# A first attention that stores its output unturned, with gathered reciprocals, and a second projection that loads it by quarters

## The diff under test

Attention 1 has no "back" job any more. ScalarE copies the PSUM bank to `OT` as before; four DMAs store its heads' rows as they are, transposed, and one DMA gathers the four rows of sums (4 x 512) into a tile `SU` of 128 x 16. VectorE takes its reciprocal into `RC` later, and another DMA stores it to `recip1` in DRAM. The ring's slots follow the plain job number. In the second projection, SyncE loads the transposed output and, spread over the 16 rows of a head, the reciprocals, each by quarters of 512 tokens; VectorE multiplies the two (`normalise`), for the first round just before use, for later rounds ahead of the values; the product is the projection's stationary operand directly. x is loaded in two halves and the bias added in four pieces, the first projection tiles no longer wait for the weights of the queries, keys and values, and VectorE's loop over rounds is written out.

```diff
@@ attention
-        RC = sb("recip", [P, 4 * GH, 1], F32)
-        OS = sb("out", [P, QH, 4 * GH, HD], F32)
+        SU = sb("sums", [P, QH, 4 * GH], F32)
+        RC = sb("recip", [P, QH, 4 * GH], F32)
...
-            after[KT + 2].append(("back", 0, 0))
-            if not (first and u == 0):
-                after[2].append(("back", -1, 1))
...
@@ attention, sync
-            def store(s, qh, base, n):
-
-                sp.wait_ge(ring_free, base + n + 4)
-                sp.dma_start(OD[s][:, 4 * qh:4 * qh + 4, :],
-                             OS[:, qh, :, :].rearrange("p (t h) d -> p t (h d)", t=4)).then_inc(stored[qh], 16)
+            def store(s, qh):
+
+                sp.wait_ge(otc, s * QH + qh + 2)
+                for h in range(GH):
+                    sp.dma_start(OD[s][HD * h:HD * h + HD, 512 * qh:512 * qh + 512], OT[VS * h:VS * h + HD, qh, :])\
+                      .then_inc(stored[qh], 16)
+                if s > 0:
+                    sp.wait_ge(recips[qh], s)
+                sp.dma_start(SU[:, qh, :], OT[HD:P:VS, qh, :]).then_inc(gathered[qh], 16)
+
+            def store_recips(s, qh):
+
+                sp.wait_ge(recips[qh], s + 1)
+                sp.dma_start(RD[GH * s:GH * s + GH, 512 * qh:512 * qh + 512], RC[:, qh, :]).then_inc(rstored[qh], 16)
...
                     if blk == 4 and not (first and u == 0):
-                        store(s - 1, 1, base, back_number(jobs, u, -1, 1))
+                        store(s - 1, 1)
+                    if blk == 2 and not (first and u == 0):
+                        store_recips(s - 1, 0)
+                    if blk == KT + 2 and not (first and u == 0):
+                        store_recips(s - 1, 1)
                     if blk == KT + 4:
-                        store(s, 0, base, back_number(jobs, u, 0, 0))
+                        store(s, 0)
...
@@ attention, tensor
-                else:
-                    pe.wait_ge(otc, halves + QH * j[1] + j[2] + 2)
-                    for qt in range(4):
-                        mm = nc.tensor.transpose(psR[:, slot, P * qt:P * qt + P],
-                                                 OT[:, j[2], P * qt:P * qt + P], ident[:, :])
...
@@ attention, vector
-                    nc.vector.reciprocal(RC[:, :, :], o[:, :, HD:HD + 1]).then_inc(recips, 1)
-                    dve.wait_ge(recips, half + 1)
-                    dve.wait_ge(stored[qh], steps * 16 + (16 * j[1] + 16))
-                    nc.vector.tensor_tensor(OS[:, qh, :, :], o[:, :, 0:HD], RC[:, :, :].to_broadcast([P, 4 * GH, HD]),
-                                            ALU.mult).then_inc(ring_free, 1)
...
+            def invert(s, qh):
+
+                dve.wait_ge(gathered[qh], 16 * s + 16)
+                if s > 0:
+                    dve.wait_ge(rstored[qh], 16 * s)
+                nc.vector.reciprocal(RC[:, qh, :], SU[:, qh, :]).then_inc(recips[qh], 1)
...
+                    if blk == 7 and s > 0:
+                        invert(s - 1, 1)
+                    if blk == BLK - 1:
+                        invert(s, 0)
...
@@ project, sync
+            def load_attn(j, q):
+                rows = ON.rearrange("(b c p) t -> b p c t", b=B, c=2)
+                heads = RN.rearrange("(b c h o) t -> b c h o t", b=B, c=2, o=1)
+                b, at, of = 2 * j + q // 2, slice(512 * q, 512 * q + 512), slice(512 * (q % 2), 512 * (q % 2) + 512)
+                sp.dma_start(O[:, :, at], rows[bass.ds(b, 1)].rearrange("b p c t -> (b p) c t")[:, :, of])\
+                  .then_inc(oload[q], 16)
+                for c in range(2):
+                    sp.dma_start(RC[:, c, at], heads[bass.ds(b, 1), c].rearrange("b h o t -> (b h) o t")[:, :, of]
+                                 .to_broadcast([NH // 2, HD, 512])).then_inc(oload[q], 16)
+
+            if not first:
+                load_attn(0, 0)
+                sp.dma_start(WP[:], W["proj_w"].rearrange("(c p) n -> p c n", p=CC)).then_inc(pload, 16)
+                sp.dma_start(BP[:, :], W["proj_b"].rearrange("(o n) -> o n", o=1).to_broadcast([P, C]))\
+                  .then_inc(pload, 16)
+                for q in range(1, 4):
+                    load_attn(0, q)
...
@@ project, gpsimd
-                    for b in range(2):
-                        for g in range(NG):
-                            pool.dma_start(O[:, KT * b:KT * b + KT, GH * HD * g:GH * HD * g + GH * HD],
-                                           ON[j * (2 * NG) + (b * NG + g)])\
-                                .then_inc(oload, 16)
-                    pool.dma_start(X[:, :, :], IN[bass.ds(j * PAIR, PAIR), :].rearrange("(t p) c -> p t c", p=P))\
-                        .then_inc(xload, 16)
-
-                    pool.wait_ge(wload, NW)
-                    pool.wait_ge(xload, j * 16 + 16)
-                    nc.gpsimd.tensor_tensor(X[:, :, :], X[:, :, :], BP[:, :].rearrange("p (o c) -> p o c", o=1)
-                                            .to_broadcast([P, NT, C]), ALU.add).then_inc(xb, 1)
+                    for q in range(2):
+                        pool.dma_start(X[:, KT * q:KT * q + KT, :], IN[bass.ds(j * PAIR + L * q, L), :]
+                                       .rearrange("(t p) c -> p t c", p=P)).then_inc(xload[q], 16)
+
+                    pool.wait_ge(pload, 32)
+                    for q in range(4):
+                        pool.wait_ge(xload[q // 2], j * 16 + 16)
+                        x = X[:, 4 * q:4 * q + 4, :]
+                        nc.gpsimd.tensor_tensor(x, x, BP[:, :].rearrange("p (o c) -> p o c", o=1)
+                                                .to_broadcast([P, 4, C]), ALU.add).then_inc(xb, 1)
...
@@ project, tensor
-            def turn_attn(i, j):
...
-                for c in range(2):
-                    mm = nc.tensor.transpose(psQ[0:CC, i % 2, P * c:P * c + P], O[:, i, CC * c:CC * c + CC], ident[:, :])
-                mm.then_inc(otp, 1)
-
-            def proj(i, j):
-                pe.wait_ge(ots, j * NT + i + 3)
+                if i % 4 == 0:
+                    pe.wait_ge(on, j * 4 + (i // 4 + 1))
                 pe.wait_ge(x2, j * NT + i + 1)
                 for c in range(2):
-                    mm = nc.tensor.matmul(PROJ[i % 4][:, 0:C], OTs[:, i % 2, c, :], WP[:, c, :], start=(c == 0), stop=(c == 1))
+                    mm = nc.tensor.matmul(PROJ[i % 4][:, 0:C], O[:, c, P * i:P * i + P], WP[:, c, :], start=(c == 0), stop=(c == 1))
...
@@ project, vector
+            def normalise(j, chunks):
+
+                for q in chunks:
+                    at = slice(512 * q, 512 * q + 512)
+                    dve.wait_ge(oload[q], j * 48 + 48)
+                    nc.vector.tensor_tensor(O[:, :, at], O[:, :, at], RC[:, :, at], ALU.mult).then_inc(on, 1)
...
                 low_half(j, 0)
...
+                if not first and not last:
+                    normalise(j + 1, range(4))
                 dve.wait_ge(vst, j * 96 + 16)
                 for n in range(NT // 2):
...
-                    if first and n == 5:
+                    if n == 5:
                         low_half(j, 1)
...
-                if not first:
-                    low_half(j, 1)
-                else:
+                if first:
```

More of the change, by code:

```diff
@@ L41, in make_identity, with attention @@
                             base=0, pattern=[[-1, P]], channel_multiplier=1).then_inc(done, 1)
-def attention(nc, name, rel, scale, QK, RL, RLH, VN, OD, onehot_dram, head, early=None):
+def attention(nc, name, rel, scale, QK, RL, RLH, VN, OD, onehot_dram, head, RD, early=None):
     QR = (3 if rel else 4) * HD
@@ L99, in attention @@
         cleared = sem("cleared")
-        recips = sem("recips")
         paced = sem("paced")
         stored = [sem(f"stored{i}") for i in range(QH)]
+        gathered = [sem(f"gathered{i}") for i in range(QH)]
+        recips = [sem(f"recips{i}") for i in range(QH)]
+        rstored = [sem(f"rstored{i}") for i in range(QH)]
         TERMS = ((0, 0), (0, 1), (1, 0)) if rel else ((0, 0), (0, 1), (1, 0), (1, 1))
@@ L150, in slot_of @@
             return n % 3
[L152 to L162, removed]
         def rows_number(jobs, u):
@@ L323, in step @@
                         for qh in range(QH):
-                            sp.wait_ge(stored[qh], 16 + 16 * 2 * NG)
+                            sp.wait_ge(stored[qh], 16 * 2 * NG)
                     if early is not None and last and u == 0 and blk in range(6, 12):
@@ L334, in step @@
                 else:
-                    store(s, 1, base, back_number(jobs, u, 0, 1))
+                    store(s, 1)
+                    for qh in range(QH):
+                        store_recips(s, qh)
             for u in range(2):
@@ L344, in _, with job @@
             for qh in range(QH):
-                sp.wait_ge(stored[qh], 16 * STEPS + 16)
+                sp.wait_ge(stored[qh], 64 * STEPS)
+                sp.wait_ge(rstored[qh], 16 * STEPS)
         @block.tensor
         def _(pe):
```

(69 more changed lines are left out.)

84 lines of the change are left out of this document (34 added, 50 removed).

## The computation

```python
# x: (8, 32, 32, 192); 12 heads of 16; L = 1024 tokens an image
x = x + conv_attention(group_norm(x))      # attention 1, relative positions
t = tokens(x)
t = t + attention(layer_norm(t))           # attention 2
t = t + experts(layer_norm(t))             # 16 experts, argmax gate

def conv_attention(v):
    q, k, v = split(v @ qkv_w + qkv_b)
    attn = softmax(q * scale @ k.T + rel_h + rel_w)
    out = attn @ v                         # per head, (1024, 16)
    return out @ proj_w + proj_b           # the 192 x 192 projection
```

## Baseline

| what | of before |
|---|---|
| median of 3 runs | 3056.38 us |
| profiled execution: its own time, its span | 3056.76 us, 3055.1 us |
| busy, PE / DVE / ACT / POOL | 2732.7 / 2344.8 / 1981.4 / 836.7 us |
| stretch 340 to 1370 us (attention 1): PE / DVE / ACT busy | 987.0 / 955.9 / 706.4 us of 1030 |
| stretch 1370 to 1600 us (its last steps, the seam, the second projection) : PE / DVE / ACT busy | 188.5 / 95.1 / 112.4 us of 230 |
| DMA share in these two stretches | 0.48, 0.40 |
| granted clock in these two stretches | 0.98, 0.90 |
| score matmuls' idle time that a load of `relh` rows ended (page, part 5) | 38.3 us |

### Its profile

The page is one execution under the profiler, slowest core; times in us unless marked ns, Lnnn a source line. Parts: engine busy times, 40 slices in busy tenths (PEclk is TensorE's granted clock), DMA queues, the critical chain, the costliest instruction groups (busy, mean ns, idle before and its releaser), DMA issues. The chain is left out here.

```text
span 3055.1 us, 57593 instructions
## 1 busy us (share of the span) xinstructions
PE 2732.7 (89%) x21041; PEld 1057.3 (35%) x21041; DVE 2344.8 (77%) x3737; ACT 1981.4 (65%) x3323; POOL 836.7 (27%) x1362
## 2 busy tenths in 40 slices
PE   5887899999999999998699699999999999987776
PEld 4665122222222222222466322222222222266655
DVE  4554899999999999993255599999999999854222
ACT  2443276766776766767244299999999999945333
POOL 0011333333333333321423111111111111010776
PEclk9777699999999999999799799999999999975999
DMA  5675545445445445442456231111111111140221
GB/s 119 198 226 175 103 97 108 95 95 105 96 95 110 94 96 107 95 89 53 121 147 187 83 90 41 44 44 44 44 44 44 43 44 44 48 129 21 62 64 43
DMA packets 172284, 274.20 MB, mean 90 GB/s; under 512 B 57516, under 2 KB 107382, under 8 KB 167426
## 3 DMA queue, kind: packets, MB, share of 16 engines
q0 software_dynamic: 61280, 155.70, 22.6%
q1 hardware_dynamic: 110756, 115.19, 13.2%
HBM read 174.41 MB, written 96.80 MB: 89 GB/s over the span
## 5 line engine op out<-in xcount | busy, mean ns | idle before, releaser
L461 ACT ACTIVATE a_probs<-a_psS 128x1024 f32<-128x1024 f32 x768 | 744.2, 1021 | 378.7 <-PE a_psS L373 378.6
L938 DVE TENSOR_REDUCE a_halfmax<-a_psR 128x2 f32<-128x1024 f32 x768 | 884.4, 1218 | 12.8 <-PE a_psR L764 12.6
L886 ACT ACTIVATE a_probs<-a_psS 128x512 f32<-128x512 f32 x1536 | 835.0, 597 | 84.4 <-PE a_psS L780 66.8
L507 DVE TENSOR_REDUCE a_halfmax<-a_psR 128x1 f32<-128x512 f32 x768 | 492.7, 686 | 39.7 <-PE a_psR L355 36.9
L507 DVE TENSOR_REDUCE h_halfmax<-a_psR 128x1 f32<-128x512 f32 x768 | 490.4, 685 | 29.6 <-PE a_psR L355 26.8
L801 PE MATMUL a_psO<-a_probs,a_v 128*17 128x256 f32 x6144 | 482.1, 386 | 21.6 <-ACT a_outT L868 20.3
L373 PE MATMUL a_psS<-a_qrows,a_krows 121*128 121x512 f16 x1536 | 402.2, 384 | 39.4 <-DMA a_qrows<-relh 38.3
L384 PE MATMUL a_psO<-a_probs,a_v 128*17 128x512 f32 x3072 | 408.3, 604 | 0.6 <-ACT a_probs L461 0.6
L801 PEld LDWEIGHTS a_psO<-a_probs,a_v 128*17 128x17 f32 x6144 | 103.6, 95 | 321.2 <-ACT a_probs L886 263.9
L1290 PE MATMUL p_psQ<-p_xnT,p_wqk 96*128 96x512 f32 x384 | 186.7, 651 | 16.0 <-DVE p_xnT L1444 13.9
L373 PEld LDWEIGHTS a_psS<-a_qrows,a_krows 121*128 121x128 f16 x1536 | 120.6, 98 | 227.2 <-DMA a_qrows<-relh 58.9
(11 more groups left out here) (217 smaller groups left out, 3221.8 us busy)
## 6 DMA issues: line engine op xcount, KB each, us to landing
qk<-p_half SPq DMA_DIRECT2D x96, 256.0 KB, 3.4
a_qrows<-rel POOLq DMA_DIRECT2D x96, 256.0 KB, 4.3
a_qrows<-qk POOLq DMA_DIRECT2D x144, 128.0 KB, 4.8
a_v<-v POOLq DMA_DIRECT2D x96, 136.0 KB, 2.4
relh<-p_rel SPq DMA_DIRECT2D x48, 256.0 KB
attn<-a_out SPq DMA_DIRECT2D x96, 128.0 KB, 2.3
v<-p_v SPq DMA_DIRECT2D x36, 272.0 KB, 3.4
rel<-p_rel SPq DMA_DIRECT2D x36, 256.0 KB
```

What stands on the lines that cost most here:

```text
L461: nc.scalar.activation(PT[:, blk % 2, 2 * pair:2 * pair + 2, :], psS[:, b0:b0 + 2, :], ACT.Exp, scale=scale).then_inc(exped, 1)
L507: nc.vector.tensor_reduce(mx[:, unit, half:half + 1], psR[:, slot, :], AX.X, ALU.max)\
L886: nc.scalar.activation(PT[:, blk % 2, o, :], psS[:, bank(m), :], ACT.Exp, scale=scale)\
L938: nc.vector.tensor_reduce(MX[:, unit:unit + UNITS // QH // 2 + 1:UNITS // QH // 2, kh], psR[:, slot, :].rearrange("p (r k) -> p r k", r=2) ...
```

## On the chip

Change in run time: -0.44%.

The changed kernel takes 3044.21 us (median of 6 runs, 3040.95 to 3049.76); the kernel before took 3060.17 us on the same chip (6 runs). The ratio is 0.9956, 95% interval 0.9941 to 0.9971: faster by 0.44%, about 16 us, where 43 were forecast. The time lies just above the range of 2990 to 3042 us. The profiled executions, 3055.1 and 3043.2 us of span, differ by 11.9 us.

| stretch | before | changed | difference |
|---|---|---|---|
| start to attention 1's first copy of its output (ScalarE) | 384.58 | 383.75 | -0.8 |
| first to last copy of attention 1's output | 1062.10 | 1043.17 | -18.9 |
| last copy to the second projection's first instruction | 4.34 | 7.02 | +2.7 |
| to its first residual add (VectorE) | 31.18 | 28.96 | -2.2 |
| to its first matmul of the queries | 22.91 | 29.97 | +7.1 |

The account below looks back on a forecast made before the run. Attention 1 was taken as held by TensorE and VectorE together, and the rounds as then paced by VectorE's residual and norm chain. Gains of 20 + 12 + 11 = 43 us gave 3013 us, 8 times in 10 between 2990 and 3042 us.

Parts of the forecast that it names:

- the projection was to give 23: Second projection: gain forecast from the seam, 12 us, and the rounds, 11 us.
- Attention 1, 20 us kept of 31: Attention 1's ring: dropping the turned output's job 48 times saves at most 31 us, of which 20 are kept.
- the other 11: Attention 1: part of the 31 us not kept, for VectorE's reciprocal and SyncE's six transfers a half instead of one.
- The seam, 12 us net: Attention 1's end into the projection: earlier loads, shorter first bias piece and x in halves, less the sums' work; 12 us gained.
- the loads go out at once, about 9 us earlier: Seam: loads no longer wait for all weights, so they start about 9 us earlier.
- The end of attention: Seam: last sums must be gathered, inverted and stored before attention 1 can end, costing about 5 us.
- The rounds, 11 of the 25.7 us: Projection's rounds: TensorE loses 25.7 us of turning matmuls; 11 counted, as VectorE's residual and norm chain then sets the pace.
- In time in which it waits for ScalarE: Projection's rounds: VectorE's four added multiplications a round fall in time in which it waits for ScalarE.
- The sum: Whole kernel: 20 + 12 + 11 = 43 us gained, so 3013 us.
- The way to the other side: Attention 1: added SyncE transfers delay relh rows, VectorE's waits hold the ring; 45 us loss, 3078 us; slower by over 0.5%: 0.05.

Follow-up runs that it names:

- all three repairs: Changed kernel with starting increments ahead of the loads, all four quarters multiplied before the first residual, later multiplications ahead of the first low half: 3039.80 us, ratio 0.9939.
- one repair at the seam only: Changed kernel with starting increments moved ahead of the first loads (3042.22 us), or with all four quarters multiplied before the first residual (3041.98 us).
- the two other kernels with that projection: Changed kernel without the sums' gathers, reciprocals and stores in attention 1 (3036.62 us), and changed kernel with the turning job put back (3062.61 us).

## Review

### Why the prediction was right or wrong

The main cause of the measured outcome: the kernel is 0.44% faster because attention 1's ring has lost the turning job. With that job alone put back into the changed kernel, it took 3062.6 us, 0.29% more than the kernel before, and attention 1 between its first and last copy of the output took 1061.9 us, as before (1062.1), in place of 1043.2. All the rest of the change, its work on the second projection above all, cost time: the projection was to give 23 us and took 3 to 9.

- *Attention 1, 20 us kept of 31 (48 turned outputs of 0.64 us).* The size was right: 18.9 us, but in part by luck. The reason given for the other 11, the added reciprocals and SyncE's six transfers a half, was mostly not it. TensorE's wait for relh rows, the operand rows that a score matmul needs, grew from 38.3 to 53.9 us (24 waits to 47), and with the sums' traffic left out it was still 52.3; with the turning job back it was 41.6. The job had stood, once a step, in time in which the next block's relh rows were on their way; without it that time is a wait. The sums' traffic and the reciprocals together cost about 4 us by one profile each.
- *The seam, 12 us net, from the end of attention 1 into the first round of the projection.* This is the step that failed first: "the loads go out at once, about 9 us earlier". x's load goes out later in its stage, 19.2 us after the first instruction in place of 14.8, since GpSimd waits for a starting increment that stands behind 20 transfers in SyncE's list. A kernel with only that increment moved ahead had its first residual add 18.9 us into the stage in place of 29.0. The end of attention was mis-sized the other way: the last gather, reciprocal and store cost 2.7 us, not 5. And the four multiplications inside the first round were priced nowhere: the stretch from the first residual add to the queries went from 22.9 to 30.0 us, and to 20.8 in a kernel that multiplied all quarters before. The seam, from attention's last copy to the queries, took 66.0 us in place of 58.4: 7.5 us lost for 12 forecast (4.3 to 6.7 in the three other kernels with that code).
- *The rounds, 11 of the 25.7 us of TensorE's turning matmuls.* Failed. VectorE's chain of residual and norm was named as what sets the pace, and it did so before as well: it was busy 16.0 us of 19.5 and waited 0.2 for TensorE, so shorter work on TensorE had nothing to give. "In time in which it waits for ScalarE" was wrong by its place: the multiplications, 4.6 us, follow the low half that ends that wait, and stand ahead of the values. With them ahead of the low half, queries and values of three rounds took 110.6 us, against 116.2 to 119.0 in five kernels with them behind it and 115.9 before. The rounds took 3.6 us more in the changed kernel's profile, and 0.8 to 4.7 more in the four others with the same rounds.
- *The sum.* 43 us forecast, 16 measured. The way to the other side that was named, relh rows delayed in SyncE's queue, did not come about, as the loads of relh rows landed in 3.1 us before and after; the loss came from the projection, which the forecast had as a gain.

A further part is the granted clock, TensorE's speed as a share of the full one. In the residual stretches the kernel before had 0.93 to 0.94 in its three later rounds and 19.5 us each time. The changed kernel had 0.86 to 1.00 and 18.9 to 20.3 us, and a kernel with all three repairs of the projection 0.82 and 22.5 us in two rounds of three. But 22.4 to 22.7 us at 0.81 also came up once each in two kernels with one repair at the seam only, and over all rounds the mean clock was 0.94 before, 0.92 to 0.95 in the changed kernel and the four others with its rounds, and 0.90 with three repairs. Where it was 0.82, with all three repairs, VectorE waited 3.1 us for TensorE, in the kernel before 0.2: at the lower clock TensorE helps to set the pace of this stretch. So the clock varies more from round to round in the changed code; that its mean fell for want of the turning matmuls is not shown. Matmuls of the same shape took 2.92 us for eight at the lower of the two clock levels (1.2 GHz) and 1.46 at the higher (2.4 GHz). The Trainium skill, page "TensorE: Matmul & The Clock Gate", part 1, puts it so: "the default state is throttled, and activity releases the throttle"; the traces agree, as the clock was lowest at the seam (0.50 to 0.56 in the changed kernel and three kernels with repairs), where TensorE was busy 1.8 to 5.5 us of 19 to 29. That the lower clock alone takes back the repairs' gain was not isolated: with all three the stretch from attention 1's last copy to attention 2's first went from 336.6 us (330.7 and 331.6 in the two other kernels with that projection) only to 328.0, as it was before the change (327.4), and late reciprocals at the seam have a part in that.

### What to carry to other kernels

Price a job that is taken out of a shared ring at each of its places: where a transfer is awaited just behind it, it was filling time, and part of the saving, here half, comes back as a wait for that transfer. When a load is moved to a new queue, follow every increment that stands behind it in that queue's list, also the starting values of counters: another engine's load may hang on it. And take work off an engine only in a stage in which it sets the pace; here TensorE was relieved in a stretch that VectorE paced, and VectorE was given more to do on its way to the values.

### What the runs showed of the hardware

A transfer of the bias row of 96 KB in SBUF landed 6.8 us after its issue with the seam's other loads, and 13.9 us after it when a load of x was under way beside it; x's own halves took 12.4 us in place of 8.4. And the clock granted to the same code differs from round to round: the 48 queries matmuls of a round took 20.8 us at 1.00 and 23.1 at 0.90, and the residual stretch of the changed projection took 18.9 us at 1.00 in one profile and 22.65 at 0.81 in another. Three microseconds in one profiled round are therefore no measure of an edit.
